# Seeding z's PSUM banks with the bias and adding x straight from PSUM

### What is the reference?

```python
y = conv1d(x, weight, padding=4, groups=4) + (c @ c_weight.T)[:, :, None] + bias[None, :, None]
z = einsum('bsd,od->bso', y, W) + b
u = einsum('bsd,edr->ebsr', y, A)
m = einsum('ebsr,ero,e->bso', u, B, p_scores)
gamma = minimum(0.5 * norm(z) / (norm(m) + 1e-6), 1.0)     # norms over the last axis
out = x + z + gamma * m
# x is 64 x 64 x 1024 float32; W is 1024 x 1024, 9 taps, E * R = 128
```

### Which lines change?

ScalarE copies half of b_rows into a z bank (a seed), and z's matmuls accumulate on it, the first one included. Two small matmuls at the very start open the two banks. VectorE adds x to the PSUM bank and writes x_keep; ScalarE squares each bank (512 columns) straight from PSUM. The bank is seeded again once it is both added and squared. zb, GpSimd's additions and the separate code for the last tile's halves are gone; GpSimd adds the two halves' sums of squares instead. b_rows is loaded ahead of the first chunk of W, chunks 5 and 6 pass through two new stage slots, and x's first two tiles are loaded ahead of chunk 5. In the diff a line of "..." stands for lines left out.

```diff
         yt = sb("yt", [P, 2, NB, J])
-        zb = sb("zb", [P, W2, O])
+        toep_stage = sb("toep_stage", [P, G * 3 * P])
         squares = sb("squares", [P, O // 2])
-        stage = sb("stage", [P, 4, 2 * (EVEN + ODD)])
+        stage = sb("stage", [P, 6, 2 * (EVEN + ODD)])
         half = sb("half", [P, 2])
-        ssq = sb("ssq", [P, W2, 2])
-        ssq_half = sb("ssq_half", [P, 1])
+        ssq = sb("ssq", [P, W2, 3])
         norms = sb("norms", [P, W2, 2])
...
         cond_nat, bias_nat, p_col = small[:, 0:N], small[:, N:N + G], small[:, N + G:N + G + 1]
-        toep_nat = zb[:, :, :].rearrange("p w o -> p (w o)")[:, 0:G * 3 * P].rearrange("p (g c m) -> p g c m", g=G, c=3)
+        toep_nat = toep_stage[:, :].rearrange("p (g c m) -> p g c m", g=G, c=3)
         a_nat = stage[:, 3, 0:O]
...
         w_nat = [stage[:, 0, 0:O], stage[:, 1, 0:O], stage[:, 2, 0:O], x_keep[:, 1, 0, :], x_keep[:, 1, 1, :],
-                 x_keep[:, 0, 0, :], x_keep[:, 0, 1, :], stage[:, 0, 0:O]]
+                 stage[:, 4, 0:O], stage[:, 5, 0:O], stage[:, 0, 0:O]]
...
             return 4 * t + g + 1
+
+        def z_count(f, w, h):
+            return 2 * h + w + 1 if isinstance(f, int) and f == 0 else 4 * f + 2 * w + h + 1
+
+        def z_bank(f, w, h):
+            return z_ps[:, w if isinstance(f, int) and f == 0 else h, :]
...
             load_first(1)
+            sp.dma_start(b_rows[:, :], ffn_b.rearrange("(a o) -> a o", a=1).partition_broadcast(P)
+                         ).then_inc(b_rows_loaded, 16)
             for k in range(2):
...
                 load_w(k)
-            sp.dma_start(b_rows[:, :], ffn_b.rearrange("(a o) -> a o", a=1).partition_broadcast(P)
-                         ).then_inc(b_rows_loaded, 16)
-            for k in range(4, WCH - 1):
+            load_w(4)
+            for w in range(W2):
+                load_x(0, 0, w)
+            for k in range(5, WCH - 1):
                 load_w(k)
...
                 load_group(2, g)
-            sp.wait_ge(w_ready, 3)
-            sp.wait_ge(w_pool_ready, 8)
-            for t in range(2):
-                for w in range(W2):
-                    load_x(t, t, w)
+            sp.wait_ge(w_ready, 2)
+            sp.wait_ge(w_pool_ready, 6)
+            for w in range(W2):
+                load_x(1, 1, w)
...
                                wt_hi[:, q, cols], wt_lo[:, q, cols]) for q in (2 * part, 2 * part + 1)],
-                             first=(part == 0), last=(part == 3))
+                             first=False, last=(part == 3), seeded=True)
...
                 if part == 0:
-                    pe.wait_ge(z_biased, 4 * f + 2 * w + h - 1)
+                    pe.wait_ge(z_seeded, z_count(f, w, h))
                 mm = z_part(par, w, h, part)
...
                 pe.wait_ge(*w_split(4 * h + part))
-                if part == 0 and h:
-                    pe.wait_ge(z_biased, w + 1)
                 if part == 0:
+                    pe.wait_ge(z_seeded, z_count(0, w, h))
                     pe.wait_ge(y_lo_ready, 2 * w + 2)
...
                              half_of(wt_hi[:, q, :], h), half_of(wt_lo[:, q, :], h))
-                            for q in (2 * part, 2 * part + 1)], first=(part == 0), last=(part == 3))
+                            for q in (2 * part, 2 * part + 1)], first=False, last=(part == 3), seeded=True)
                 if part == 3:
...
             pe.wait_ge(warm_set, 1)
+            for w in range(W2):
+                pe.matmul(z_ps[:, w, :], warm[:, :], warm[:, :].unsqueeze(1).to_broadcast([P, BANK // P, P]),
+                          start=True, stop=True).then_inc(z_opened, 1)
             keep_warm(m_ps[:, 1, :], WARM)
...
-            def square_z(f, w):
-                act.wait_ge(z_biased, 3 + w if isinstance(f, int) and f == 0 else 4 * f + 2 * w + 2)
-                act.activation(squares[:, :].bitcast(BF16), zb[:, w, :], ACT.Square,
-                               accum_out=ssq[:, w, 0:1]).then_inc(squared, 1)
-
-            def square_m(f, w, after_z=True):
-                act.wait_ge(squared, 4 * f + 2 * w + after_z)
+            def seed(f, w, h):
+                if isinstance(f, int) and f == 0 and h == 0:
+                    act.wait_ge(z_opened, w + 1)
+                else:
+                    act.wait_ge(x_added, z_count(f, w, h) - 2)
+                    act.wait_ge(z_squared, z_count(f, w, h) - 2)
+                copy(z_bank(f, w, h), half_of(b_rows, h)).then_inc(z_seeded, 1)
+
+            def square_z(f, w, h, added=True):
+                act.wait_ge(z_done, z_count(f, w, h))
+                if added:
+                    act.wait_ge(x_added, z_count(f, w, h))
+                else:
+                    act.wait_ge(m_squared, LAST + 1)
+                    act.wait_ge(z_squared, z_count(f, w, h) - 1)
+                if not (isinstance(f, int) and f == 0):
+                    act.wait_ge(norms_ready, W2 * f + w - 1)
+                act.activation(half_of(squares[:, :].bitcast(BF16), h), z_bank(f, w, h), ACT.Square,
+                               accum_out=ssq[:, w, 2 * h:2 * h + 1]).then_inc(z_squared, 1)
+
+            def square_m(f, w):
+                act.wait_ge(z_squared, 4 * f + 2 * w + (0 if isinstance(f, int) and W2 * f + w == LAST else 2))
                 act.wait_ge(m_done, W2 * f + w + 1)
                 act.activation(squares[:, :].bitcast(BF16), m_ps[:, :, :].rearrange("p h c -> p (h c)"), ACT.Square,
-                               accum_out=ssq[:, w, 1:2]).then_inc(squared, 1)
+                               accum_out=ssq[:, w, 1:2]).then_inc(m_squared, 1)
...
             w_high(0)
+            act.wait_ge(b_rows_loaded, 16)
+            for w in range(W2):
+                seed(0, w, 0)
             y_high(0, 0, 0)
...
             x_high(1, 1)
+            square_z(0, 0, 0)
+            seed(0, 0, 1)
             w_high(4)
...
             w_high(7)
+            square_z(0, 1, 0)
+            seed(0, 1, 1)
             y_high(1, 1, 1)
...
             x_high(2, 0)
-            square_z(0, 0)
+            square_z(0, 0, 1)
+            seed(1, 0, 0)
             square_m(0, 0)
...
             x_high(2, 1)
-            square_z(0, 1)
+            square_z(0, 1, 1)
+            seed(1, 0, 1)
             square_m(0, 1)
...
                 y_high(t, par, 0)
+                square_z(f, 0, 0)
+                seed(f, 1, 0)
                 x_high(t, 3)
                 y_high(t, par, 1)
-                square_z(f, 0)
+                square_z(f, 0, 1)
+                seed(f, 1, 1)
                 square_m(f, 0)
...
                 y_high(t, par, 2)
+                square_z(f, 1, 0)
+                seed(f + 1, 0, 0)
                 if more:
...
                 y_high(t, par, 3)
-                square_z(f, 1)
+                square_z(f, 1, 1)
+                seed(f + 1, 0, 1)
                 square_m(f, 1)
...
             u_high(STEPS - 1)
-            square_z(STEPS - 1, 0)
+            for h in range(H):
+                square_z(STEPS - 1, 0, h)
+                seed(STEPS - 1, 1, h)
             square_m(STEPS - 1, 0)
-            square_m(STEPS - 1, 1, after_z=False)
+            square_m(STEPS - 1, 1)
             for h in range(H):
-                act.wait_ge(squared, 2 * LAST + 1 + h)
-                act.wait_ge(z_biased, 2 * LAST + 1 + h)
-                act.activation(half_of(squares[:, :].bitcast(BF16), h), half_of(zb[:, 1, :], h), ACT.Square,
-                               accum_out=(ssq[:, 1, 0:1], ssq_half[:, :])[h]).then_inc(squared, 1)
+                square_z(STEPS - 1, 1, h, added=False)
...
-            def z_bias(f, w, h):
-                dve.wait_ge(z_done, 4 * f + 2 * w + h + 1)
-                dve.tensor_tensor(half_of(zb[:, w, :], h), z_ps[:, h, :], half_of(b_rows, h),
-                                  ALU.add).then_inc(z_biased, 1)
+            def add_z(f, par, w, h, turn, squared=False):
+                dve.wait_ge(x_loaded[par][w], 16 * turn + 16)
+                dve.wait_ge(z_done, z_count(f, w, h))
+                if squared:
+                    dve.wait_ge(z_squared, z_count(f, w, h))
+                dve.tensor_tensor(half_of(x_keep[:, par, w, :], h), z_bank(f, w, h), half_of(x_keep[:, par, w, :], h),
+                                  ALU.add).then_inc(x_added, 1)
...
                 work_gamma(f, w)
-                dve.wait_ge(x_added, tile + 1)
+                dve.wait_ge(x_added, z_count(f, w, 1))
                 dve.scalar_tensor_tensor(x_keep[:, par, w, :], m_ps[:, :, :].rearrange("p h c -> p (h c)"),
...
             dve.wait_ge(sum_ready, 1)
-            dve.wait_ge(b_rows_loaded, 16)
             dve.wait_ge(toep_ready, G)
-            def first_bias(h, w):
-                dve.wait_ge(z_done, 2 * h + w + 1)
-                dve.tensor_tensor(half_of(zb[:, w, :], h), z_ps[:, w, :], half_of(b_rows, h),
-                                  ALU.add).then_inc(z_biased, 1)
-
-            first_bias(0, 0)
```

(88 more changed lines are left out.)

### What does the profiler show before the change?

The page is one execution under the profiler, slowest core; times in us unless marked ns, Lnnn a source line. Parts: engine busy times, 40 slices in busy tenths (PEclk is TensorE's granted clock), DMA queues, the critical chain, the costliest instruction groups (busy, mean ns, idle before and its releaser), DMA issues.

```text
span 541.6 us, 8028 instructions
## 1 busy us (share of the span) xinstructions
PE 522.9 (97%) x2754; PEld 449.8 (83%) x2754; DVE 344.4 (64%) x543; ACT 184.5 (34%) x292; POOL 202.6 (37%) x195
## 2 busy tenths in 40 slices
PE   6897999999999999999999999999999999999994
PEld 6686888888888888888888888888888888888883
DVE  4867477474767748476674747667484776748423
ACT  5353432242433224233232424323242432333211
POOL 2460525344432534433253443325344332533220
PEclk9788999999999999999999999999999999999998
DMA  8814323141422314142231413223131322321101
GB/s 273 332 39 155 120 98 116 59 158 39 152 81 96 117 58 155 39 155 78 96 118 58 155 39 140 93 92 121 58 137 57 130 103 83 130 85 62 66 16 63
DMA packets 21036, 57.21 MB, mean 106 GB/s; under 512 B 2464, under 2 KB 2976, under 8 KB 21024
## 3 DMA queue, kind: packets, MB, share of 16 engines
q1 hardware_dynamic: 21024, 57.06, 30.1%
HBM read 40.27 MB, written 16.78 MB: 105 GB/s over the span
## 4 chain that ended last, share of the span: by engine, by line
PE 87%; POOL 3%; issue 3%; DVE 2%; DMA 2%; ACT 2%; SPq 1%; POOLq 0%; DVEq 0%; ACTq 0%
PE z_ps L274 59%; PE conv_ps L274 8%; PE side L274 8%; PE m_ps L274 8%; PE odd_ps L274 4%; POOL wt_lo L768 2%; DMA zb<-in_toep 1%; ACT wt_hi L423 1%; DMA x_in<-in_xc 0%; POOL x_in L761 0%; POOL x_keep L774 0%; POOL x_keep L748 0%; ACT xs_hi L423 0%; SPq L191 0%; POOL norms L756 0%
## 5 line engine op out<-in xcount | busy, mean ns | idle before, releaser
L274 PE MATMUL z_ps<-wt_hi,yT_hi 128*128 128x512 f32 x512 | 202.0, 395 | 7.0 <-DVE yT_lo L542 6.8
L274 PE MATMUL z_ps<-wt_lo,yT_hi 128*128 128x512 f32 x512 | 201.4, 393 | 0.0
L274 PE MATMUL z_ps<-wt_hi,yT_lo 128*128 128x512 f32 x512 | 200.6, 392 | 0.0
L761 POOL TENSOR_TENSOR x_in<-x_in 128x256 f32<-128x256 f32 x120 | 95.3, 817 | 264.4 <-DMA x_in<-in_xc 264.4
L274 PEld LDWEIGHTS z_ps<-wt_hi,yT_hi 128*128 128x128 f32 x512 | 97.2, 190 | 26.1 <-POOL wt_lo L768 5.1
L274 PEld LDWEIGHTS z_ps<-wt_hi,yT_lo 128*128 128x128 f32 x512 | 96.9, 189 | 21.0
L274 PEld LDWEIGHTS z_ps<-wt_lo,yT_hi 128*128 128x128 f32 x512 | 97.3, 190 | 17.1
L423 ACT ACTIVATE xs_hi<-x_in 128x768 fp32r<-128x768 f32 (+1 forms) x62 | 52.0, 840 | 143.0 <-PE conv_ps L274 136.8
L423 ACT ACTIVATE yT_hi<-yt 128x512 fp32r<-128x512 f32 x64 | 40.5, 632 | 131.1 <-DVE yt L565 131.1
L748 POOL TENSOR_TENSOR x_keep<-x_keep,zb 128x1024 f32<-128x1024 f32 x29 | 70.0, 2414 | 32.3 <-DVE zb L598 32.3
L542 DVE TENSOR_TENSOR xs_lo<-x_in,xs_hi 128x768 fp32r<-128x768 f32 (+1 forms) x62 | 70.9, 1145 | 5.3 <-ACT xs_hi L423 5.2
(11 more groups left out here) (66 smaller groups left out, 622.6 us busy)
## 6 DMA issues: line engine op xcount, KB each, us to landing
x_keep<-in_x SPq DMA_DIRECT2D x32, 512.0 KB, 3.8
x_in<-in_xc SPq DMA_DIRECT2D x62, 258.0 KB, 2.7
out<-x_keep SPq DMA_DIRECT2D x31, 512.0 KB, 2.6
stage<-in_w SPq DMA_DIRECT2D x4, 512.0 KB, 6.3
x_keep<-in_w SPq DMA_DIRECT2D x4, 512.0 KB, 9.7
stage<-in_xc SPq DMA_DIRECT2D x2, 258.0 KB, 6.9
zb<-in_toep SPq DMA_DIRECT2D x4, 128.0 KB, 5.5
b_rows<-in_b SPq DMA_DIRECT2D x1, 512.0 KB, 8.5
```

The costliest lines, as they stand in the source:

```text
L274: mm = pe.matmul(ps, a, b, start=(first and i == 0 and k == 0), stop=(last and i == len(pairs) - 1 and k == 2))
L761: pool.tensor_tensor(differences(t, g, s), even_blocks(t, g)[:, :, s:s + I], odd_blocks(t, g), ALU.subtract).then_inc(differences_ready, 1)
```

### What were the times without the change?

| | before |
|---|---|
| time, median of 3 | 543.11 us (543.06 to 543.93) |
| profiled execution: time, span | 543.71 us, 541.6 us |
| TensorE busy in the span | 522.9 us (97%) |
| VectorE busy | 344.4 us (64%) |
| ScalarE busy | 184.5 us (34%) |
| GpSimd busy | 202.6 us (37%) |
| granted TensorE clock, mean | 0.984 |
| DMA moved, first two of 40 slices | 273 and 332 GB/s |
| GpSimd's additions x_keep<-x_keep,zb | x29, 2414 ns each |
| VectorE's zb<-z_ps,b_rows | x60, 669 ns each |
| VectorE's x_keep<-m_ps,gamma,x_keep | x31, 1284 ns each |

### What was expected?

TensorE was taken to bound the kernel in the loop, which gives nothing; start delays of 6.5 us, less perhaps 2 hidden by slack and 0.2 at the end, made about +4 us: 547.1 us, 80% range 543.4 to 550.0.

### Did it help?

New time over old: 1.009, so slower.

The changed kernel takes 547.96 us (median of 4 runs, 547.44 to 548.62) against 543.09 us, a ratio of 1.009 (95% interval 1.0074 to 1.0106): slower by 4.9 us. The profiled execution took 547.44 us, with a span of 545.6 us, 4.0 us over the profiled execution before.

The account below looks back on a forecast made before the run.

Parts of the forecast that it names:

- The loop gives nothing back: In the loop, swapping 60 bias additions and relieving GpSimd ends no wait of TensorE, so no time is gained.
- b_rows ahead of W and two seeds ahead of yT_hi: 2.3 us: In the start, b_rows's load (1.6 us) and two ScalarE seeds (0.61 us each) delay yT_lo and the chunks some 2.3 us.
- The first pair: 3.2 us: In the start, a square waiting for VectorE's addition, and a seed, delay chunk 4's split by some 3.2 us.
- The second pair, ahead of b's split: 1 us: In the start, a second square and seed ahead of b's split cost about 1 us.
- TensorE's slack hides 2 us: In the start, TensorE's slack hides perhaps 2 us of the 6.5 us of delays.
- The end gains 0.2 us: At the end, an addition of 0.68 us goes and a small GpSimd one comes: 0.2 us less.
- The sum: +4 us: Whole kernel: the start's delays less TensorE's slack and the end's gain make it about 4 us slower.
- the strongest way to the other side: Start's waits overlap with slack and feeds finish earlier, leaving only the end's gain, 542.5 us; faster had 0.09.

### Why was the prediction right, and where its terms missed?

The main cause of the slowdown is the order of ScalarE's work in the start. To seed z's first bank a second time, ScalarE must first square it, and to square it it waits for VectorE to have added x. This pair, a square and a seed, was put ahead of the split of W's chunk 4, and held it up by 3.22 us: 4.69 us instead of 1.47 passed between the splits of x_in and that of chunk 4. The chunk feeds GpSimd's low parts, they stand ahead of the third convolution group's differences, and TensorE waited 2.9 us there. With that pair alone moved behind chunk 5's split the kernel took 544.62 us, a ratio to the kernel before of 1.0009 (0.9994 to 1.0024) where the whole change had 1.009; in the traces the loop was entered 2.24 us sooner, with a lower clock in the start (below). With a pair of the same work put alone into the kernel before, that one became slower by 2.8 us (ratio 1.0052, 1.0028 to 1.0075).

Step by step:

- **The loop gives nothing back.** Right. TensorE bounds it, and 445.05 us lie between the second tile's m and the m of tile 29 in both traces, though GpSimd has 69 us less to do over the span and ScalarE 40 us more.
- **b_rows ahead of W and two seeds ahead of yT_hi: 2.3 us.** Right at the first z matmul, which came 2.12 us later (16.32 against 14.20 us). But by the splits of x_in only 1.48 us of it were left (28.73 against 27.25). The two parts, a load of 1.6 us and two seeds of 0.61, add up to 2.8 us, and the prediction put down 2.3 without saying why. With b_rows loaded late and both seeds kept, the first z matmul came at 14.57 us: the load's part was 1.75 us, and 0.37 were left for the seeds and all else. Part of the 2.12 us then went with the clock. TensorE took 1.91 us for the six matmuls of chunk 1 instead of 2.57: in the stretch that holds them the kernel before was granted 0.61 (17 to 20 us) and the changed one 0.83 (19 to 22 us). The kernel before came to full clock between 19 and 20 us, the changed one at 20, with less of its work done by then. The two rows, first the kernel before:

```profile
17.00:20.00 3.00, 2.79 (x10) 2.23 (x10) 3.00 (x4) 0.40 (x1) 0.25 (x1) 0.61 0.99 386
...
19.00:22.00 3.00, 2.79 (x14) 2.26 (x14) 3.00 (x4) 0.04 (x1) 0.38 (x1) 0.83 1.03 409
```

- **The first pair: 3.2 us.** Right, 3.22 us measured, and the step that the sum needed.
- **The second pair, ahead of b's split: 1 us.** Wrong, nothing. That seed ends at 49.61 us, and the work behind it waits for VectorE's transpose up to 49.94. TensorE's m of the first tile came 4.70 us later, exactly what chunk 4's split had lost already (33.42 against 28.72). With the second pair left standing and the first pair, the early b_rows load, the two early seeds and x's early loads all undone, the second tile's m started at 60.52 us, against 60.47 in the kernel before.
- **TensorE's slack hides 2 us.** Mis-sized: behind chunk 4's split it hid nothing. Of the sum of 6.5 us 0.2 us was too much at the first z matmul, 0.6 us went with the clock, as above, and 1 us was the second pair. 4.70 us were left at the first tile's m and 4.79 at the second's.
- **The end gains 0.2 us.** Mis-sized, the gain is 0.75 us: 2.81 instead of 3.56 us from the last z matmul to the last x_keep. The addition of 0.69 us fell out as said, but GpSimd's small addition took 0.19 us there, where 0.5 had been allowed, and replaced one of 0.16 us on VectorE.
- **The sum: +4 us.** 4.79 less 0.75 is 4.04 us, the difference of the spans. The medians of the times differ by 4.87 us, with 4.0 to 5.8 us by the interval. The prediction's terms add up to 4.3 us (6.5 less 2 less 0.2), put down as about 4. That this came so near is in part luck: 2 us were taken off for slack that did not hide them, and that was made good by 0.8 us too much ahead of the splits of x_in, 1 us too much for the second pair and 0.5 us too little for the end's gain.

The early loading of x was not in the sum at all. Behind the pair it costs nothing that a trace shows: with it alone moved back the second tile's m started at 65.50 us against 65.26, and the ratio was 1.008 (1.0057 to 1.0103). It costs about 1 us once the pair, the early load of b_rows and the first two seeds are gone: then the split of x_in waits for GpSimd and the second tile's m starts at 61.57 us, and with x's loads moved back too at 60.52. That last kernel, whose loop and end are those of the change, with b left out of half of the first two tiles, had a ratio of 0.9976 (0.9961 to 0.9991) to the kernel before. So what the prediction named as the strongest way to the other side, a start without loss and the end's gain alone (542.5 us), exists, but it needs another start.

What stays open: how much of the time behind the splits of x_in is due to b_rows's load and how much to the two early seeds. With b_rows loaded late and both seeds kept the first z matmul came 1.75 us sooner, but GpSimd's differences then ran beside VectorE's subtractions, and the second tile's m started at 65.28 us, no sooner (548.42 us, ratio 1.0067, 1.0037 to 1.0098). No run leaves the two seeds out alone.

### What carries over to other kernels?

When a change swaps work in a loop that one engine fills, price the loop at zero as long as the other engines keep room in it, and look at the start and the end. In the start, ask of each engine's queue what stands behind the inserted instruction: here one square and one seed of 1.3 us together cost 3.2 us, since the queue also took over their wait for another engine, and an early seed of a bank that is first needed 9 us later (the matmul at 42.75 us, the seed done at 33.49) could stand behind the next two splits. A pair whose followers wait for something else costs nothing, as the second one shows; so look for a releaser behind it before adding it up.

### What did the runs show of the hardware?

VectorE's subtraction of two SBUF tiles, 128x512 to fp32r, took 0.68 us alone and 1.17 us while GpSimd subtracted beside it: with b_rows loaded late GpSimd subtracted from 26.31 to 28.52 us and VectorE's two subtractions began at 26.80 and 27.90. With the pair later, b_rows late and the early seeds out, three in a row took 1.17, 1.16 and 1.16 us (from 25.04 us) beside GpSimd's from 24.59 to 28.92. In the whole kernel, GpSimd's 128x256 subtractions took 737 ns without its additions of x, against 817 before, and VectorE's xs_lo 1045 against 1145 ns; no run shows which of the changes brought those means down. The Trainium skill, GPSIMD Engine Reference, section 1 (Specifications), says that GpSimd shares its SBUF interfaces with VectorE and that the two contend when, among other cases, a VectorE instruction has two SBUF inputs; the trace agrees, with those 0.68 and 1.17 us. VectorE's x_keep<-z_ps,x_keep, with one input in PSUM, took 678 ns on average, against 669 ns for the zb<-z_ps,b_rows that it replaces, which also has one input in PSUM.

ScalarE's copy of 512 columns into PSUM took 602 ns, against 0.61 us for one into SBUF. The Trainium skill, PSUM — Partial Sum Buffer, in The four PSUM rules, says that writes by VectorE and ScalarE leave the status bits alone by which a matmul accumulates or overwrites, and that a matmul's write sets them. The trace agrees as far as it shows which matmuls run, two opening ones of z_ps<-warm at 1.0 us and none again for the 64 seeds; the bits themselves no run here shows.

The matmuls of a start meet a clock that differs between executions of nearly the same schedule: in the changed kernel the granted clock was 0.50 (the lower level, 1.2 GHz) from 16 to 20 us and 1.00 (2.4 GHz) from 20 to 22, and with the pair moved it was 0.50 in 20 to 22 us as well, though TensorE had stood idle up to the first z matmul in both (5.57 and 5.48 us, to 16.32 and 16.20). That moved the splits of x_in by 0.92 us (28.73 and 29.65), about as much as the smaller terms of the sum, so distances inside one trace (1.47, 4.69, 4.47 us) told the cause better than start times did.
